# Attention, top-1 experts and two layer norms on one core: semaphores, order of products and order of stores changed

## The diff under test

Small loads: `bvec`, `bv_row` and `w_r` get one semaphore each in place of a common one, and the second group of x is loaded ahead of `w_r`. At the start ScalarE does one of the two key chunks and then the signs of the second group; VectorE does the other key chunk and the high part of the values. In the passage, both `low_weights` calls go behind the last scatter, the last router call starts on its first chunk alone, and three filler counts fall (20 to 15, 8 to 4, and at the start they are moved). In the experts, the products with x_l come last. On GpSimd, a turn does `second_rstd` first, then the last tile of expert n-3, and then two tiles of n-2.

```diff
--- before.py
+++ after.py
@@ -161,13 +161,16 @@
         o_s = alone[:, :, 0:CT, :]
 
         x_in = [sem(f"x_in{q}") for q in range(NG)]
-        small_in = sem("small_in")
+        bvec_in = sem("bvec_in")
+        bv_row_in = sem("bv_row_in")
+        w_r_in = sem("w_r_in")
         zero_step = sem("zero_step")
         zero_out = sem("zero_out")
         consts = sem("consts")
         consts_step = sem("consts_step")
         table_ready = sem("table_ready")
         bsgn_ready = sem("bsgn_ready")
+        bv_row_ready = sem("bv_row_ready")
         qksgn_ready = sem("qksgn_ready")
         sgn_ready = sem("sgn_ready")
         vs_ready = sem("vs_ready")
@@ -189,6 +192,7 @@
         x1_late = sem("x1_late")
         x1_turned = sem("x1_turned")
         x1t_ready = sem("x1t_ready")
+        x1t_late = sem("x1t_late")
         lgt_done = sem("lgt_done")
         lgt_ready = sem("lgt_ready")
         logits_done = sem("logits_done")
@@ -267,10 +271,11 @@
             load_x(0, 0)
             for n, v in enumerate((bv_q, bv_k)):
                 sp.dma_start(bvec[:, n, :], v.rearrange("(c p) -> p c", p=P),
-                             allow_slow_non_contiguous=True).then_inc(small_in, 16)
-            sp.dma_start(bv_row[:, :], bv_v.partition_broadcast(P)).then_inc(small_in, 16)
-            sp.dma_start(w_r[:, :, :], w_router.rearrange("(c p) e -> p c e", p=P)).then_inc(small_in, 16)
-            for q in range(1, NG):
+                             allow_slow_non_contiguous=True).then_inc(bvec_in, 16)
+            sp.dma_start(bv_row[:, :], bv_v.partition_broadcast(P)).then_inc(bv_row_in, 16)
+            load_x(0, 1)
+            sp.dma_start(w_r[:, :, :], w_router.rearrange("(c p) e -> p c e", p=P)).then_inc(w_r_in, 16)
+            for q in range(2, NG):
                 load_x(0, q)
 
             sp.wait_ge(zero_step, 3)
@@ -461,7 +466,7 @@
                     values_low(b + 1, 1)
 
             pool.wait_ge(consts, 10)
-            pool.wait_ge(bsgn_ready, 2)
+            pool.wait_ge(bv_row_ready, 1)
             values_signed(0, 0)
             pool.wait_ge(v_ready, 1)
             values_signed(0, 1)
@@ -522,13 +527,13 @@
             def turn(R, n):
 
 
-                if n >= 3:
-                    store(R, n - 3, range(1))
                 if n >= 2:
                     second_rstd(R, n - 2)
+                if n >= 3:
+                    store(R, n - 3, range(CT - 1, CT))
                 numbers(R, n)
-                if n >= 3:
-                    store(R, n - 3, range(1, CT))
+                if n >= 2:
+                    store(R, n - 2, range(CT - 1))
 
             turn(0, 0)
             turn(0, 1)
@@ -540,12 +545,11 @@
                     turn(R, n)
             RL = (E - 4) // U
             turn(RL, 3)
-            store(RL, 1, range(1))
             second_rstd(RL, 2)
-            store(RL, 1, range(1, CT))
-            store(RL, 2, range(1))
+            store(RL, 1, range(CT - 1, CT))
+            store(RL, 2, range(CT - 1))
             second_rstd(RL, 3)
-            store(RL, 2, range(1, CT))
+            store(RL, 2, range(CT - 1, CT))
             store(RL, 3)
             for par in range(2):
                 pool.wait_ge(os_out[par], 16 * CT * E // 2)
@@ -558,10 +562,8 @@
 
             act.wait_ge(consts, 10)
             s_.activation(spare[:, :], spare[:, :], ACT.Sigmoid).then_inc(table_ready, 1)
-            act.wait_ge(small_in, 64)
+            act.wait_ge(bvec_in, 32)
             s_.activation(bsgn[:, :, :], bvec[:, :, :], ACT.Sign).then_inc(bsgn_ready, 1)
-            s_.activation(bv_row[:, :], bv_row[:, :], ACT.Sign).then_inc(bsgn_ready, 1)
-            act.wait_ge(bsgn_ready, 2)
 
             def signs(b, q):
                 act.wait_ge(x_in[q], (b + 1) * 16)
@@ -666,11 +668,11 @@
                         high_weights(0, (k - NS + 4) // 2)
 
             signs(0, 0)
+            act.wait_ge(bv_row_in, 16)
+            s_.activation(bv_row[:, :], bv_row[:, :], ACT.Sign).then_inc(bv_row_ready, 1)
+            act.wait_ge(qksgn_ready, 1)
+            keys(0, 0, 0)
             signs(0, 1)
-            act.wait_ge(qksgn_ready, 1)
-            for c in range(DC):
-                keys(0, 0, c)
-            values_high(0, 0)
             batch(0, True, False)
             for b in range(1, B - 1):
                 batch(b, False, False)
@@ -801,8 +803,13 @@
                 last.then_inc(x1_turned, 1)
 
             def router(G):
-                pe.wait_ge(x1t_ready, DC * (G + 1))
+                if G == 0:
+                    pe.wait_ge(w_r_in, 16)
                 for c in range(DC):
+                    if G == B * NG - 1 and c == 1:
+                        pe.wait_ge(x1t_late, 1)
+                    else:
+                        pe.wait_ge(x1t_ready, DC * G + c + 1)
                     for i in range(GT):
                         last = mm(ps[i * E:(i + 1) * E, M0, 0:P], w_r[:, c, :], x1_t[:, c, i * P:(i + 1) * P],
                                   start=(c == 0), stop=(c == DC - 1))
@@ -863,19 +870,17 @@
             keep_warm(26, moving=identb[:, :])
             turn_signs(0, 0)
             keep_warm(12, moving=identb[:, :])
-            pe.wait_ge(qt_ready, 1)
-            turn_signs(0, 1)
-            keep_warm(6, moving=identb[:, :])
             for k in range(SB):
                 scores(0, k)
-            keep_warm(2, bank=M0)
+            turn_signs(0, 1)
+            keep_warm(6, bank=M0)
             batch(0, True, False)
             for b in range(1, B - 1):
                 batch(b, False, False)
             batch(B - 1, False, True)
             G = B * NG - 1
             pe.wait_ge(al_ready, B * NS)
-            keep_warm(20)
+            keep_warm(15)
             pe.wait_ge(slot_ready, G)
             for c in range(DC):
                 for i in (0, 2, 1, 3):
@@ -909,7 +914,6 @@
                 if f == 0:
                     pe.wait_ge(wl_ready, e + 1)
                     pe.wait_ge(xh_ready, e + 1)
-                    pe.wait_ge(xl_ready, e + 1)
                 atleast(pe, h_ready, FC * (e - 1) + f + 1)
                 for u in range(2):
                     o = ps[:, 2 + 2 * f + u, 0:CAP]
@@ -917,8 +921,14 @@
                         wh = w_h[:, p, 2 * u + c, f * P:(f + 1) * P]
                         wl = w_l[:, p, 2 * u + c, f * P:(f + 1) * P]
                         mm(o, wh, x_h[:, p, c, :], start=(c == 0), stop=False)
-                        mm(o, wh, x_l[:, p, c, :], start=False, stop=False)
-                        last = mm(o, wl, x_h[:, p, c, :], start=False, stop=(c == DC - 1))
+                        mm(o, wl, x_h[:, p, c, :], start=False, stop=False)
+                if f == 0:
+                    pe.wait_ge(xl_ready, e + 1)
+                for u in range(2):
+                    o = ps[:, 2 + 2 * f + u, 0:CAP]
+                    for c in range(DC):
+                        wh = w_h[:, p, 2 * u + c, f * P:(f + 1) * P]
+                        last = mm(o, wh, x_l[:, p, c, :], start=False, stop=(c == DC - 1))
                 last.then_inc(gu_done, 1)
 
             def down(R, n):
@@ -948,7 +958,7 @@
             pe.wait_ge(slot_ready, B * NG)
             pe.wait_ge(rest_clear, 1)
             turn_x(0, 0)
-            keep_warm(8, bank=M0)
+            keep_warm(4, bank=M0)
             turn(0, 0)
             turn(0, 1)
             with pe.Fori(0, (E - 4) // U) as R:
@@ -1128,8 +1138,11 @@
                             queries(b + 1 if q in AHEAD else b, q)
 
             queries(0, 0)
+            dve.wait_ge(qt_ready, 1)
+            v_.tensor_scalar(k_t[:, 1, 0:GQ], q_t[:, 1, 0:GQ], qk_sgn[:, 1:2], None, ALU.mult).then_inc(kt_ready, 1)
+            dve.wait_ge(vs_ready, 1)
+            v_.tensor_copy(v_hl[:, 0, 0:GT, :], v_f32).then_inc(vh_ready, 1)
             queries(0, 1)
-
             dve.wait_ge(vh_ready, 1)
             v_.tensor_tensor(v_hl[:, 1, 0:GT, :], v_f32, v_hl[:, 0, 0:GT, :].bitcast(F32), ALU.subtract)\
                 .then_inc(v_ready, 1)
@@ -1141,7 +1154,6 @@
             add_pair(B - 1, 3, 0)
             add_pair(B - 1, 3, 2)
             statistics(G, 1)
-            low_weights(0, 0)
             dve.wait_ge(rstd_step, G * RN + 2 + 1)
             dve.wait_ge(scattered[1], (2 * B - 1) * 16 * GT)
             for i in range(GT // 2, GT):
@@ -1149,8 +1161,7 @@
                                  ALU.subtract, ALU.mult).then_inc(x1_late, 1)
             dve.wait_ge(x1_turned, G + 2)
             dve.wait_ge(logits_done, G)
-            v_.tensor_copy(x1_t[:, 1, :], ps[:, M0 + 1, :]).then_inc(x1t_ready, 1)
-            low_weights(0, 1)
+            v_.tensor_copy(x1_t[:, 1, :], ps[:, M0 + 1, :]).then_inc(x1t_late, 1)
             pick(G, 0)
             pick(G, 1)
             place_and_gate(G, 1)
@@ -1160,6 +1171,9 @@
             v_.memset(xs[CREST:P, :, CFULL, :], 0.0).then_inc(rest_clear, 1)
             v_.memset(zmv[:, :, :, :], 0.0).then_inc(zmv_clear, 1)
```

(3 more changed lines are left out.)

## The program it belongs to

```python
x = layernorm(x + attn(x)); x = layernorm(x + ffn(x))          # x: 4 x 2048 x 256, float32
def attn(x):       # per batch, t = 2048, d = 256
    Q, K, V = sign(x*sign(bq)), sign(x*sign(bk)), x*sign(bv)
    a = sigmoid(4 * Q @ K.T / 16) where causal else 0
    return a @ V
def ffn(x):        # 8192 tokens, 32 experts, capacity 320
    probs = softmax(x @ w_router); top1 = argmax(probs); gate = probs[top1]
    pos = rank of the token among those of its expert; accepted = pos < 320
    buf[top1*320 + pos] = x                                     # scatter
    y = (silu(buf @ w_gate) * (buf @ w_up)) @ w_down            # per expert, 256 x 256 each
    return x + (y[slot] * gate if accepted else 0)
```

## The kernel as it stood

| what | value |
|---|---|
| median of 3 runs | 600.33 us (599.32 to 600.62) |
| the profiled execution | 599.48 us, span 597.8 us |
| PE busy over the span | 553.2 us (93%) |
| PE busy, 420 to 500 us (experts) | 80.00 of 80 us |
| PE busy, 577 to 597.8 us (the end) | 0.00 us |
| POOL busy over the span | 386.8 us (65%) |
| granted clock of TensorE, 331 to 348 us | 0.90 |

### Its profile

One profiled execution on the slowest core, in us unless ns is written; L12 is line 12 of the kernel. 1 busy time (PEld: TensorE's weight loads), 2 busy tenths in 40 slices (PEclk: granted clock), 3 DMA queues, 4 the chain that ended last, 5 costly groups with the idle time before them and its releaser, 6 DMA issues. The chain is left out here.

```text
span 597.8 us, 13890 instructions
## 1 busy us (share of the span) xinstructions
PE 553.2 (93%) x4197; PEld 477.7 (80%) x4236; DVE 398.6 (67%) x1015; ACT 383.4 (64%) x755; POOL 386.8 (65%) x579
## 2 busy tenths in 40 slices
PE   5999999999999999999998799999999999999940
PEld 4889898898888989889895388888888888888830
DVE  1647777758686676966766347777777777777730
ACT  5896778977789788697782125555555555565530
POOL 3662877678767777768753605666666666777772
PEclk9999999999999999999999989999999999999985
DMA  8992131233302333063110235666666666666300
GB/s 259 361 324 85 48 107 37 78 100 107 107 33 72 103 107 101 26 211 103 66 51 6 65 98 164 182 189 186 195 178 189 195 193 180 190 181 197 107 21 24
DMA packets 68207, 78.16 MB, mean 131 GB/s; under 512 B 7934, under 2 KB 59374, under 8 KB 68160
## 3 DMA queue, kind: packets, MB, share of 16 engines
q1 hardware_dynamic: 60992, 63.26, 35.0%
q0 software_dynamic: 7168, 14.30, 6.6%
HBM read 44.29 MB, written 37.90 MB: 137 GB/s over the span
## 5 line engine op out<-in xcount | busy, mean ns | idle before, releaser
L780 PE MATMUL ps<-v_hl,hl_ring 128*128 128x256 f32 x544 | 176.0, 323 | 0.0
L781 PE MATMUL ps<-v_hl,hl_ring 128*128 128x256 f32 x544 | 153.3, 282 | 0.0
L782 PE MATMUL ps<-v_hl,hl_ring 128*128 128x256 f32 x544 | 153.1, 281 | 0.0
L509 POOL DMA_INDIRECT out_dram<-alone,ids x96 | 98.4, 1025 | 54.9 <-ACT alone L707 34.2
L780 PEld LDWEIGHTS ps<-v_hl,hl_ring 128*128 128x128 f32 x544 | 103.2, 190 | 15.3 <-issue 1.4
L781 PEld LDWEIGHTS ps<-v_hl,hl_ring 128*128 128x128 f32 x544 | 103.5, 190 | 2.4
L987 DVE TENSOR_TENSOR hl_ring<-ps,hl_ring 128x512 fp32r<-128x512 f32 (+3 forms) x160 | 93.2, 601 | 18.3 <-ACT ps L595 13.0
L782 PEld LDWEIGHTS ps<-v_hl,hl_ring 128*128 128x128 f32 x544 | 103.1, 190 | 0.0
L593 ACT ACTIVATE hl_ring<-ps 128x512 fp32r<-128x512 f32 (+3 forms) x160 | 85.4, 534 | 15.1 <-PE ps L761 13.2
L934 PE MATMUL ps<-xall,a_buf 128*128 128x256 f32 (+1 forms) x384 | 92.9, 384 | 1.1 <-DVE a_buf L1176 1.1
L424 POOL DMA_INDIRECT expert_rows<-xrow,slot x64 | 64.6, 1009 | 45.0 <-issue 32.3
(11 more groups left out here) (124 smaller groups left out, 1005.1 us busy)
## 6 DMA issues: line engine op xcount, KB each, us to landing
expert_rows<-xs SPq DMA_DIRECT2D x40, 258.0 KB, 7.4
xs<-expert_rows SPq DMA_DIRECT2D x32, 258.0 KB, 3.0
xall<-in_L_attn_x_dram SPq DMA_DIRECT2D x16, 512.0 KB, 4.5
out_dram<-alone SPq DMA_DIRECT2D x16, 512.0 KB, 3.2
xall<-in_L_ffn_w_gate_dram SPq DMA_DIRECT2D x32, 256.0 KB, 3.8
xall<-in_L_ffn_w_up_dram SPq DMA_DIRECT2D x32, 256.0 KB, 4.1
xall<-in_L_ffn_w_down_dram SPq DMA_DIRECT2D x32, 256.0 KB, 4.4
xs<-expert_rows SPq DMA_DIRECT2D x32, 64.5 KB, 3.1
```

The costliest lines, as they stand in the source:

```text
L509: g_.indirect_dma_start(out=out_rows, out_offset=bass.IndirectOffsetOnAxis(ap=ids[0:rows, n % U, t:t + 1], axis=0), in_=o_s[0:rows, p, t, ...
L780: mm(o, ah, v_hl[:, 0, j, :], start=(j == 0 and i % 2 == 0), stop=False, skip_group_check=True)
L781: mm(o, ah, v_hl[:, 1, j, :], start=False, stop=False, skip_group_check=True)
L782: last = mm(o, al, v_hl[:, 0, j, :], start=False, stop=(j == GT * g + i), skip_group_check=True)
```

## Measured

Change in run time: +1.7%.

The changed kernel takes 610.11 us (median of 9 runs, 607.67 to 612.12), beside 599.69 us for the kernel before (median of 10 runs, 599.32 to 602.01). The ratio is 1.017, 95% interval 1.0152 to 1.0189: it is slower, where 596.2 us, and so faster, was forecast.

The account below looks back on a forecast made before the run. The prediction took TensorE's own work alone to bound the experts; 600.3 less 2.4 at the end and 1.8 in the passage, with zero for the start, gave 596.1 us. It predicted 596.2 us, range 593.8 to 599.3 us.

Parts of the forecast that it names:

- The failed step: In the experts: TensorE is busy without a gap, so only its own work counts, with as many reordered products as before.
- The end: Behind the last product: one store fewer behind expert 29's row scales, which no longer wait for a store; 2.4 us gained.
- The passage: Between attention and the experts: earlier rstd 0.8, router 0.3 and first expert 0.7 us, a gain of 1.8 us.
- the router: In the passage: the router starts on its first chunk alone, which gives 0.3 us more.
- the first expert: End of the passage: four fillers, not eight, and products that don't need x_l come first; 0.7 us gained.
- The term of the rstd: In the passage: with VectorE's low weights moved away from GpSimd's last rstd, it is out 0.8 us earlier.
- The forecast's doubt: In the passage: the filler of 15 lengthens TensorE's idle stretch from 1.7 to about 2.1 us, which may cost clock.
- The start: At the kernel's start: ScalarE begins earlier, but the first weights' low part stands behind more work; counted as zero.
- The forecast's terms: At the start: ScalarE may begin over 1 us earlier; the first low weights' chain gets about 1.7 us more work.
- The rival: In each expert: waiting for x_l opens a 0.15 us TensorE gap, 4.8 us over 32, so 601 us; slower given 0.06.

## Review

### Why the prediction was wrong

The forecast was 596.2 us, faster than before, and the measured time is 610.11 us, slower by 1.7%.

**The main cause, which the forecast left out.** It took the experts as bound by TensorE alone, looked at GpSimd's stores only behind the last product, and so gave the new order of stores a gain. But GpSimd's turn (its work for one expert: row scales, token numbers, three stores) was nearly as long as TensorE's: before the change GpSimd had 0.24 us of slack in 7.1 us. The new order cuts the three stores of a turn in two groups. A store behind other work starts 0.7 to 1.1 us late, one behind a store 0.30 us late, so that the idle time ahead of the three grows from 1.70 to 2.16 us and the turn to 7.35 to 7.57 us in steady state, past TensorE's 7.1. The 32 experts then take 241.1 us in place of 228.4, of which 1.56 us are a last down product at a low clock, for which nothing on the way to the end waited. The runs show it from both sides: with the old order of stores put back alone the changed kernel took 599.42 us, and the kernel before with the new order alone took 611.81 us. With the new order kept, but the copy of the token numbers moved ahead so that the three stores follow each other, it took 594.87 us and the turn was 7.10 us. What in the engine makes a store start late behind other work stays open.

**The failed step.** "In the experts TensorE is busy without a gap, so there only its own work counts." The first half was so: 80.00 busy us from 420 to 500 us. The second half doesn't follow: an engine that is 0.24 us from the bound is a bound as soon as 0.46 us is laid on it. What the runs showed in its place is a GpSimd turn of 7.47 us in the mean, for which TensorE, through ScalarE's wait for the row scales, had to wait. The numbers stood in the trace of before, where GpSimd's rows showed 7.1 us from one turn's scales to the next, with a wait of only 0.2 to 0.3 us in it. Its busy share of 65% hid that, since its late starts aren't counted as busy. Part of the growth is of another kind: with the slack gone, the first operation of the row scales starts while VectorE still makes low weights, and takes 0.36 to 0.52 us in the steady turns in place of 0.24. In one such turn it ended at 465.17, 0.09 us behind VectorE's operation, which ran from 463.86 to 465.08. The Trainium skill, in "SBUF — State Buffer", section "SBUF: two separate sides", says that VectorE and GpSimd share a pair of ports, which one of them holds for a whole instruction where VectorE's has two inputs in SBUF and GpSimd's reads SBUF. The trace agrees in that GpSimd's operation ended just behind VectorE's, here and in the last rstd before the change (323.47 behind 323.39).

**The end.** A gain of 2.4 us was forecast, from one store fewer and an earlier start of the scales. With the stores in one row, the last stretch from the last product's end to the last store's end fell from 12.18 to 9.71 us, 2.47 us. In the changed kernel it reads 11.46 us, but only because the last down product ended 1.56 us late, at the low clock; without that it would be 13.02 us, as with the new order of stores alone (13.02), and so 0.84 us longer than before. There a group of stores is cut by the token numbers and GpSimd came to the end in arrears. From the row scales of expert 29 to the last store, as the forecast counted it, the changed kernel gained 0.80 us. The mechanism and the size were right where the turns had slack. The forecast's 0.91 us for each store is that of the shortest; the stores took 0.91 to 1.12 us.

**The passage.** A gain of 1.8 us between attention and the experts was forecast: 0.8 from moving VectorE's low weights away from GpSimd's rstd, 0.3 from the router, 0.7 at the first expert. The first expert product starts 2.04 us earlier in the changed kernel's trace. Of that 0.46 us was there at VectorE's last residual sum (319.87 before, 319.41 after), in attention, where executions differ by as much (320.36 with the old stores put back), so the passage itself gave 1.58 us: 1.10 up to the first scatter of the last group, as forecast, and 0.48 behind it. For that last part the forecast counted from the end of the fillers at 347.70, but the first product had started at 347.35, so less was to be gained. The term of the rstd is as forecast: the first operation took 0.21 us in place of 1.09, once VectorE's low weights no longer ran beside it. The forecast's doubt, that a shorter filler (products that only keep TensorE busy) may cost clock, is neither borne out nor refuted. Behind a filler of 15 in place of 20, TensorE stood idle for 1.92 us in place of 1.72. With 15, its granted clock in the window from 326 to 330 us was 1.00, 0.57 and 0.50 in the three traces that have it; with 20 it was 1.00, 0.76 and 0.71 in the three others. From VectorE's last residual sum to the first scatter of the last group that is 13.07, 13.45 and 14.29 us with the changed passage, and 14.17, 14.56 and 14.75 us with the old one. So a fall went with 0.4 to 1.2 us, and it came with either filler.

**The start.** Nothing was forecast, and 0.08 us is what it gave. ScalarE's signs of x began 3.0 us earlier and the chain from them to VectorE's first low weights grew by nearly as much. The forecast's terms were over 1 us and 1.7 us, so both were too small and cancelled by luck. At least in part the chain grew because VectorE's half of the keys ran beside GpSimd's signed values and took 2.27 us, to 10.75 us, where ScalarE's like half took 0.72 us and GpSimd's operation ended at 10.60.

**The rival.** A gap of 0.15 us for each expert, from a wait for x_l (the low part of an expert's rows) in the middle of TensorE's products, was named as the strongest way to slower, 601 us. With that reordering alone the kernel took 598.31 us, so it wasn't that. The right rival, a GpSimd turn that outgrows TensorE's, was not named, and the chance of 0.06 for slower was far too small for a change that touches the loop of an engine whose slack had not been read.

### What to carry to other kernels

Before work is reordered on an engine off the critical path, read its turn from start to start in steady state and the wait at its end: that wait, not its busy share, is what may be spent. Keep GpSimd's indirect stores in one row, since each return to them from other work had a start price here of 0.7 to 1.1 us, against 0.3 us in a row. And take a change of many parts apart at its loop first: 0.4 us a turn in a loop of 32 outweighed every gain outside it.

### What the runs showed of the hardware

- Where an indirect store of GpSimd stood behind another indirect store, 0.30 to 0.31 us of idle time lay ahead of it; in the experts' turns it was 0.71 to 0.77 us behind the row scales and 1.04 to 1.10 us behind the copy of the numbers, but for single outliers. The profile names ScalarE for some and "issue" for others as what ended it, at about the same length. What part of it is the waits' own work in GpSimd's program and what part the engine's wasn't taken apart.
- Operations of GpSimd and VectorE that overlapped grew: 0.21 to 1.09 us for a 128 x 4 operation of GpSimd beside VectorE's low weights (1.19 us), 0.89 to 1.92 us for a power of 128 x 3 and 0.32 to 1.06 us for a copy beside low weights of 1.22 us, and 2.27 us for VectorE's multiply of a 128 x 512 bf16 chunk beside GpSimd's product of 2.34 us, where ScalarE took 0.72 us for a like chunk.
- Behind the same idle stretch of TensorE its clock stayed up in one trace and fell in another. Between attention and experts, kernels with an idle stretch of 1.92 us had a granted clock of 1.00, 0.57 and 0.50 in the 4 us from 326, and kernels with one of 1.72 us had 1.00, 0.76 and 0.71. Ahead of the last down product TensorE stood idle for 2.17 us both in the changed kernel and in the kernel before with the new order of stores: the product ran in 4.56 us in the one (granted clock down to 0.51) and in 3.00 us in the other (1.00). One trace of each kernel doesn't show what a filler does to the clock.
- GpSimd's turns are given here from start to start. The Trainium skill, in "Perfetto Trace Analysis", section "GPSIMD Engine Instruction", calls a GpSimd instruction's span unreliable and advises that spacing. No run here tests how far the spans are off. By spacing, the turns of the kernel before lie between 7.05 and 7.16 us from 402 to 473 us.
